# Value products in rounds over a pair of heads, row sums by transposes, in a fused attention and mixture-of-experts kernel

### Which function is being tuned?

```python
# x: (8, 512, 128) f32; 16 heads of 8, latent width 32, 7 experts of width 352
xn = layernorm(x)
q, k, v = heads(xn @ c_attn_w.T + c_attn_b)           # 16 heads
q_lat, k_lat, v_lat = q @ q2l_w.T + q2l_b, k @ kv2l_w.T + kv2l_b, v @ kv2l_w.T + kv2l_b
q_lat, k_lat = rope(q_lat), rope(k_lat)
att = softmax(causal((q_lat @ wqk_w.T + wqk_b) @ k_lat.T * 32 ** -0.5))
y = (att @ v_lat) @ l2o_w.T + l2o_b                    # per head, then joined
attn = y @ cproj_w.T + cproj_b
ffn = weighted(shared_swiglu(xn), swiglu of the best of 7 experts per token)
return x + attn + ffn
```

### What does the change do?

It keeps four steps of `prob` instead of two and does the value products of a pair of heads in four rounds over the next two steps, one key tile per round: a quadrant of `Y` then belongs to one batch and one head, accumulates over all four rounds, and the four matmuls of a round have equal widths. `v_all` holds 9 columns per head (8 values and a one) with no zeros between heads. The row sums come by four transposes of `ysb` with the identity, two steps later than before and one slot earlier, and `sumsel` is gone. The turning of finished rows and the output products move by two steps; the program ends two steps later. SyncE issues the rows of maxima before the loads of `KQ`, and the three latent loads of a group in three steps instead of one.

```diff
-VC = 9
+VB = H + 2
...
-FIRST, LAST = -7, STEPS + 2
+FIRST, LAST = -7, STEPS + 4
...
-            v_all = sb("v_all", [P, NT, VC, VP], F32)
+            v_all = sb("v_all", [P, NT, VB, VW], F32)
...
-                nc.gpsimd.memset(v_all[:], 0.0).then_inc(v_clear, 1)
-                pool.wait_ge(v_clear, 1)
-                v_pairs = v_all[:].rearrange("p t c w -> p (t c) w")
-                nc.gpsimd.memset(v_pairs[:, :, HD:VP:2 * VW], 1.0).then_inc(v_clear, 1)
+                nc.gpsimd.memset(v_all[:, :, :, HD], 1.0).then_inc(v_clear, 1)
...
-    prob = sb("prob", [P, 2, QT, PCOLS], F32)
+    prob = sb("prob", [P, 4, QT, PCOLS], F32)
...
-        pair, part = (n - 18) // H, (n - 18) % H
+        pair, part = (n - 20) // H, (n - 20) % H
...
-        return (n - 3) // 2 if n % 2 == 1 and 3 <= n <= STEPS + 1 else None
+        pair = (n - 5) // 2
+        return pair if n % 2 == 1 and 0 <= pair < STEPS // 2 else None
+
+    def values_of(n):
+
+        pair = n // 2 - 1
+        return pair if 0 <= pair < STEPS // 2 else None
...
             for n in range(FIRST, LAST):
                 G, part = chunk(n)
+                m = n + 1
+                if 0 <= m < STEPS:
+                    sp.wait_ge(mxT_copied, m + 1)
+                    for hl in range(2):
+                        sp.dma_start(KQ[KROWS + hl:KROWS + hl + 1, 1, m % SLOTS, :].bitcast(F32),
+                                     mxT[:, m % 2, hl, :].bitcast(F32)).then_inc(mx_in[m % 2], 16)
                 m = n + 4
...
-                if part == 0 and live(G + 1):
-                    load_latents(G + 1)
+                if part < 3 and live(G + 1):
+                    load_latents(G + 1, part)
...
-                        if i == 0 and n >= 2:
-                            act.wait_ge(pv_done, n - 1)
+                        if i == 0 and n >= 4:
+                            act.wait_ge(pv_done, n // 2 - 1)
...
-            def pv(m, tiles, first, final):
...
+            def value_round(pair, j, first, final):
+
+                batches, head = 2 * pair // H, 2 * pair % H
+                if first:
+                    if pair:
+                        pe.wait_ge(y_copied, pair)
                     else:
                         pe.wait_ge(y_clear, 1)
...
+                    pe.wait_ge(cut_done, 8 * pair + 8)
+                c0 = T - PW[j]
+                for b in range(2):
+                    cell, at = prob_at(b, j)
+                    for hp in range(2):
+                        q = 2 * b + hp
+                        last = nc.tensor.matmul(Y[L * q:L * q + VW, c0:T],
+                                                v_all[:, 2 * QT * batches + QT * b + j, head + hp, :],
+                                                prob[:, (2 * pair + hp) % 4, cell, at:at + PW[j]],
+                                                start=first, stop=final, skip_group_check=True)
...
-                    if slot == 2 and pair is not None:
+                    if slot == 1 and pair is not None:
                         pe.wait_ge(y_copied, pair + 1)
                         m_free()
-                        Z = M[:, 0:2 * YW * QT].rearrange("p (b q c) -> p q b c", b=2, q=QT)
+                        Z = M[:].rearrange("p (b q c) -> p q b c", b=2, q=QT)
                         for q in range(QT):
-                            last = nc.tensor.matmul(Z[:, q], ysb[:, P * q:P * (q + 1)],
-                                                    sumsel.rearrange("p (b c) -> p b c", b=2), start=True, stop=True,
-                                                    skip_group_check=True)
+                            last = nc.tensor.transpose(Z[:, q], ysb[:, P * q:P * (q + 1)], ident)
...
-                    if slot == 0 and 0 <= n - 1 < STEPS:
-                        pv(n - 1, (2, 3), True, False)
-                    if slot == 3 and 0 <= n - 1 < STEPS:
-                        pv(n - 1, (0, 1), False, True)
+                    pair = values_of(n)
+                    if (n % 2, slot) == (0, 1) and pair is not None:
+                        value_round(pair, 2, True, False)
+                    if (n % 2, slot) == (0, 3) and pair is not None:
+                        value_round(pair, 3, False, False)
+                    if (n % 2, slot) == (1, 0) and pair is not None:
+                        value_round(pair, 1, False, False)
+                    if (n % 2, slot) == (1, 2) and pair is not None:
+                        value_round(pair, 0, False, True)
```

More of the change, by code:

```diff
@@ L37 @@
 VW = HD + 1
-YW = 2 * VW
-VP = 3 * VW
-VC = 9
+VB = H + 2
 PW = [T - P * j for j in range(QT)]
@@ L65, in columns @@
     return out, at
-EARLY, EARLY_W = columns(ident=P, wvr=VC * 2 * HD)
+EARLY, EARLY_W = columns(ident=P, wvr=VB * HD)
 FOLD, FOLD_W = columns(oproj=G_PER_PAIR * C, kvT=G_PER_PAIR * C, cprojT=C, cproj_b=C, cbv=C, out_b=1, kvb=1,
@@ L71 @@
 SHARED, SHARED_W = columns(wq1=2 * C, b1=2, w13s=2 * I, w2s=3 * C)
-LATE, LATE_W = columns(cosr=T, sinr=T, mask=T, sumsel=2 * YW, wqk=P, wqk_b=1, lat_b=4)
+LATE, LATE_W = columns(cosr=T, sinr=T, mask=T, wqk=P, wqk_b=1, lat_b=4)
 def packed(table, width, **parts):
@@ L102, in shape_constants @@
     mask[:, T - P:] = np.where(np.arange(P)[None, :] <= np.arange(P)[:, None], 0.0, MASKED)
[L103 to L106, removed]
     r = np.arange(P)
@@ L116, in shape_constants @@
         "sinr": np.tile(sin * sign, (HG, 1)).astype(np.float32),
-        "sumsel": sumsel,
         "tri": (r[:, None] < r[None, :]).astype(np.float32),
@@ L266, in prologue @@
         PROJECT = {(3, 2): 0, (4, 1): 1, (4, 2): 2, (5, 1): 3, (5, 2): 4, (6, 0): 5, (6, 1): 6, (6, 2): 7}
-        XT, VB, HB, QB, SY, FB = bank[0:2], bank[2:4], bank[0:4], bank[4:6], bank[6], bank[7]
+        XT, VBK, HB, QB, SY, FB = bank[0:2], bank[2:4], bank[0:4], bank[4:6], bank[6], bank[7]
         X3 = d["x"].rearrange("(t p) c -> p t c", p=P)
@@ L406, in copy_values @@
                     act.wait_ge(v_ready, j + 1)
[L407 to L410, removed]
+                    act.wait_ge(v_clear, 1)
+                    rows = v_all[:, ts[0]:ts[-1] + 1, :, :].rearrange("p t b w -> p (t b) w")
+                    nc.scalar.copy(rows[:, :, 0:HD], VBK[j % 2][:, 0:len(ts) * VB * HD].rearrange("p (a w) -> p a w", w=HD)
                                    ).then_inc(v_copied, 1)
@@ L503, in values @@
                         for k, t in enumerate(VGROUPS[j]):
-                            w = VC * 2 * HD
-                            last = nc.tensor.matmul(VB[j % 2][:, w * k:w * (k + 1)], xnT[:, P * t:P * (t + 1)], wvr,
+                            w = VB * HD
+                            last = nc.tensor.matmul(VBK[j % 2][:, w * k:w * (k + 1)], xnT[:, P * t:P * (t + 1)], wvr,
                                                     start=True, stop=True, skip_group_check=True)
@@ L715, in clip_logits @@
                     dve.wait_ge(v_copied, len(VGROUPS))
-                    chain(nc.vector.tensor_tensor(lg[:], v_all[:, :, VC - 1, 0:E].rearrange("p t e -> p e t"),
+                    chain(nc.vector.tensor_tensor(lg[:], v_all[:, :, H, 0:E].rearrange("p t e -> p e t"),
                                                   router_b.unsqueeze(2).to_broadcast([P, E, NT]), ALU.add))
@@ L921, in attention @@
     cosr, sinr, mask = late[:, LATE["cosr"]], late[:, LATE["sinr"]], late[:, LATE["mask"]]
-    sumsel, wqk, wqk_b, lat_b = (late[:, LATE["sumsel"]], late[:, LATE["wqk"]], late[:, LATE["wqk_b"]],
-                                 late[:, LATE["lat_b"]])
+    wqk, wqk_b, lat_b = late[:, LATE["wqk"]], late[:, LATE["wqk_b"]], late[:, LATE["lat_b"]]
     S = bank[0:SBANKS]
@@ L976, in _, with load_latents @@
         def _(sp):
-            def load_latents(G):
+            def load_latents(G, r):
                 pair, g = G // G_PER_PAIR, G % G_PER_PAIR
-                if G >= 3:
+                if G >= 3 and r == 0:
                     sp.wait_ge(pa_ready, 8 * (G - 2))
[L982 to L985, removed]
+                sp.dma_start(stk[L * r:L * (r + 1), G % 2, :, :].bitcast(F32),
+                             latent[(0, 0, 1)[r], :, L * g:L * (g + 1), PT * pair:PT * (pair + 1)
+                                    ].rearrange("k i n -> i k n")).then_inc(stk_in[G % 2], 16)
             for n in range(FIRST, LAST):
                 G, part = chunk(n)
+                m = n + 1
[4 more added lines that the diff above has]
+                                     mxT[:, m % 2, hl, :].bitcast(F32)).then_inc(mx_in[m % 2], 16)
                 m = n + 4
@@ L1001, in _ @@
                                      dkq[rows, parts, g % 2, :].bitcast(F32)).then_inc(filled[slot], 16)
[L1002 to L1007, removed]
-                if part == 0 and live(G + 1):
-                    load_latents(G + 1)
-                if n % H == 6 and 0 <= n - H < STEPS:
+                if part < 3 and live(G + 1):
+                    load_latents(G + 1, part)
+                if n % H == 8 and 0 <= n - H < STEPS:
```

(45 more changed lines are left out.)

### What does the profiler show before the change?

One profiled execution on the slowest core, in us unless ns is written; L12 is line 12 of the kernel. 1 busy time (PEld: TensorE's weight loads), 2 busy tenths in 40 slices (PEclk: granted clock), 3 DMA queues, 4 the chain that ended last, 5 costly groups with the idle time before them and its releaser, 6 DMA issues. The chain is left out here.

```text
span 697.1 us, 13300 instructions
## 1 busy us (share of the span) xinstructions
PE 624.9 (90%) x3770; PEld 423.2 (61%) x3770; DVE 488.1 (70%) x1698; ACT 373.9 (54%) x912; POOL 378.6 (54%) x476
## 2 busy tenths in 40 slices
PE   5689998389999999999999999999999995799993
PEld 5567776145555555565565565555655544799993
DVE  5468673378888788788888888878767623566662
ACT  5773343026757657666766666766666663222220
POOL 8001768546666666555765665666553221267765
PEclk9899999559999999999999999999999995799997
DMA  8516864677687677588677597684667433633332
GB/s 271 181 60 198 264 204 143 145 156 164 134 191 166 133 157 167 119 201 183 128 164 164 112 202 173 144 180 100 123 135 167 92 144 93 178 32 28 31 33 23
DMA packets 58118, 99.06 MB, mean 142 GB/s; under 512 B 7072, under 2 KB 36640, under 8 KB 57792
## 3 DMA queue, kind: packets, MB, share of 16 engines
q1 hardware_dynamic: 50384, 89.61, 54.9%
q0 software_dynamic: 7376, 7.55, 6.3%
q10 hardware_dynamic: 288, 1.05, 0.4%
HBM read 27.47 MB, written 19.87 MB: 68 GB/s over the span
## 5 line engine op out<-in xcount | busy, mean ns | idle before, releaser
L1108 ACT ACTIVATE prob<-bank 128x512 f32<-128x512 f32 (+3 forms) x512 | 210.5, 435 | 134.6 <-PE bank L1220 134.2
L1319 DVE CUSTOM_DVE_ANT_0 scratch<-bank,late 128x512 bf16<-128x512 f32 (+3 forms) x512 | 228.6, 489 | 53.8 <-PE bank L1205 47.0
L1080 POOL TENSOR_SCALAR_AFFINE_SELECT prob<-prob 128x256 f32<-128x256 f32 x256 | 103.9, 406 | 178.1 <-ACT prob L1108 176.0
L1205 PE MATMUL bank<-KQ 96*128 96x256 f32 (+2 forms) x512 | 165.0, 397 | 1.9 <-DVE mx L1319 1.0
L1205 PEld LDWEIGHTS bank<-KQ 96*128 96x128 f32 x512 | 86.8, 194 | 104.0 <-issue 62.1
L1220 PE MATMUL bank<-KQ 98*128 98x256 f32 (+2 forms) x512 | 139.5, 347 | 5.4 <-DMA KQ<-mxT 3.7
L1173 PE MATMUL bank<-prob,v_all 128*18 128x256 f32 (+3 forms) x1024 | 107.2, 447 | 0.2 <-ACT ysb L1121 0.2
L1220 PEld LDWEIGHTS bank<-KQ 98*128 98x128 f32 x512 | 88.4, 191 | 24.7 <-DMA KQ<-mxT 6.6
L1412 POOL DMA_INDIRECT out<-ye,token x38 | 59.2, 1557 | 38.4 <-DVE ye L1531 18.5
L1189 PE MATMUL bank<-stk,wl 96*128 96x512 f32 x120 | 53.7, 447 | 14.7 <-PEq L271 7.4
L341 POOL DMA_INDIRECT sorted_x<-xn,pos x32 | 32.5, 1016 | 51.6 <-DVEq L796 42.8
(11 more groups left out here) (170 smaller groups left out, 1000.3 us busy)
## 6 DMA issues: line engine op xcount, KB each, us to landing
KQ<-dkq SPq DMA_DIRECT2D x192, 256.0 KB, 4.2
stk<-latent SPq DMA_DIRECT2D x48, 256.0 KB, 4.3
latent<-qkH SPq DMA_DIRECT2D x8, 512.0 KB, 2.8
latent<-qkL SPq DMA_DIRECT2D x8, 512.0 KB, 4.1
x<-in_x SPq DMA_DIRECT2D x12, 256.0 KB, 4.5
sorted_x<-pad_sb POOLq DMA_DIRECT2D x10, 260.0 KB, 5.2
xs<-sorted_x SPq DMA_DIRECT2D x5, 520.0 KB, 9.1
dkq<-in_w SPq DMA_DIRECT2D x1, 2464.0 KB, 9.3
```

Source lines behind the costliest of these rows:

```text
L1080: nc.gpsimd.affine_select(out=diag, in_=diag, compare_op=ALU.is_ge, fill=0.0, base=0, pattern=[[0, 2], [1, P]], channel_multiplier=-1).the ...
L1108: nc.scalar.activation(prob[:, n % 2, cell, at:at + PW[j]], ST[i % 2][:, lo - q0:T - q0], ACT.Exp, scale=SCALE).then_inc(exp_done, 1)
L1205: nc.tensor.matmul(S[k % SBANKS][:, 0:w], KQ[0:KROWS, 1, m % SLOTS, T * b + P * q:T * b + P * (q + 1)], KQ[0:KROWS, 0, m % SLOTS, T * b:T ...
L1319: nc.vector.tensor_tensor_reduce(scratch[:, i % 2, 0:w], S[k % SBANKS][:, 0:w], mask[:, T - w:T], 1.0, MASKED, ALU.add, ALU.max, mx[:, m % ...
```

### What were the times without the change?

| | before |
|---|---|
| measured | 696.32 us (696.3 to 699.43) |
| profiled execution | 698.83 us, span 697.1 us |
| TensorE busy | 624.9 us (90%) |
| VectorE busy | 488.1 us (70%) |
| ScalarE busy | 373.9 us (54%) |
| GpSimd busy | 378.6 us (54%) |
| mean granted TensorE clock | 0.942 of full speed |

### What was expected?

TensorE was taken to bound the kernel, with VectorE next. Value products (13.5 us) and row sums (13.8 us) were to save 27 us together, with 4 us coming back, giving 673 us, range 666 to 687.

### What happened to the run time?

The edit cost 1.4% of the run time.

The changed kernel took 705.96 us (median of 10 runs, 703.16 to 712.73) against 697.55 us of the kernel before beside it (10 runs, 693.17 to 705.37): a ratio of 1.014, 95% interval 1.01 to 1.018. The changed kernel is slower, where 673 us was forecast. The profiled execution took 708.7 us, its span 706.9 us.

A forecast was written before the change was run, and what follows sets the result against it.

The forecast's parts named there:

- The earlier issue of the maxima can remove little.: SyncE's order of issue: maxima earlier, with spread latent loads, saves little, as the wait on that transfer is 3.1 us in 320.
- The price of the value products: TensorE's value products: four equal-width rounds take 2.60 us a pair of heads instead of 3.02, 13.5 us less over 32 pairs.
- the rival rule, the sum of the columns: Value products on TensorE: group time follows summed columns, no gain; with 0.4 us wait a step, 708 us; slower given 0.04.
- The price of the row sums: Row sums on TensorE: four transposes take 0.60 us a pair instead of 1.03, 0.43 us less, 13.8 us in all.
- A step of 6.0 us: One head of two batches: the step falls from 6.4 to 6.0 us with TensorE's work, as long as VectorE keeps up.
- An average of 88% for VectorE: VectorE, 5.25 us of work a step, would be busy 88% at 6.0 us a step.
- I take 4 us for both: Time coming back: more waits of VectorE and neighbours, plus the last pair's rounds after the last exponential, 4 us together.
- the spreading: Latent loads issued over three steps: expected, with the earlier maxima, to remove little.

### Why was the prediction wrong?

**Main cause.** The kernel became 1.4% slower because SyncE now issues the rows of maxima before the KQ loads, the transfers that bring keys and queries from the buffer `dkq`. The KQ loads then wait for the maxima of their step and are issued 4 to 5 us later relative to the steps of TensorE; once in four steps ScalarE must wait until they have landed before it may overwrite `dkq` (17.4 us in 13 waits, none before), and its exponentials and TensorE stand behind it. With that order alone undone the changed kernel took 689.13 us, a ratio to the kernel before of 0.9895 instead of 1.014. That order alone, put into the kernel before, made it 3.5% slower (719.2 us).

**"The earlier issue of the maxima can remove little."** This is the step that failed: the prediction put the new order of issue at nothing, and it cost 17 us here and 24 us in the kernel before. The prediction looked at what the move could save, the 3.1 us for which TensorE waited on the maxima's transfer, and not at what it pushes back. In the kernel before, the KQ loads used SyncE's idle time before the maxima existed; the moved wait ended that. The prediction also took each transfer's reader as its only dependent. The writer of the buffer that a transfer reads from depends on it too, and here it was the first to come late: the loads were for a step four steps ahead, so the side that receives them had slack. The side that gives them had 9.8 us from issue to overwriting before, and after it the loads were 1.4 us too late at the same place.

**The price of the value products.** Right: four rounds of equal widths were to take 2.60 us a pair of heads instead of 3.02, and took 2.63. Here four matmuls on four quadrants cost what the widest costs (0.97 us for a widest of 512 columns both before and after); by the rival rule, the sum of the columns, it would have stayed at 3.02. That rival's forecast, 708 us, lies close to the 706 us measured, but by luck: its rule for the columns did not hold, and the order of issue is not in it.

**The price of the row sums.** Right in direction and a little small: 0.36 us instead of 0.89 from start to next start, so 0.53 us saved a pair where 0.43 was forecast. The forecast divided busy times (1.03 and 0.60 us), which hold the overlap with the next group.

**A step of 6.0 us.** Half right. The forecast let every us of TensorE's work come off the time as long as VectorE kept up on average. Odd steps that wait for nothing take 5.87 to 5.96 us. The even ones, in which TensorE has no value round between slots 0 and 1, take 6.3 to 6.5, because it runs into VectorE's maxima (13.9 us of idle time, 0.5 before). With the KQ loads first, a clean pair in the second half of attention takes about 12.3 us against 12.9 before: 0.6 us saved of the 0.92 us by which TensorE's own work fell. From step 5 to step 53 the distances that cover odd steps lost 12.2 us together and those that cover even steps 0.2 us. An average of 88% for VectorE hid that its work falls in bunches. With a round moved into that place as well the wait fell to 0.5 us, yet the time (686.74 us, ratio 0.9857) was not told apart from that without it.

**"I take 4 us for both" as what comes back.** Far too little. Three things were missing from it. The loads are one: a step moves 768 KB of KQ whatever its length, and the latents of a group besides. With the KQ loads first and the latent loads together again the kernel took 704.59 us instead of 689.13, so the gain hangs on the spreading that the prediction held for nothing. The second is the load of the residual rows, which the shift by two steps puts beside the latent loads, and where most of these 15 us stood. In the timeline of the changed kernel,

```profile
334.39 1.38 SPq L976 DMA_DIRECT2D stk<-latent  x1
...
335.82 1.39 SPq L1012 DMA_DIRECT2D xres<-out  x1
...
337.25 1.43 SPq L986 DMA_DIRECT2D KQ<-mxT  x2
...
345.67 1.01 PE L1211 MATMUL bank<-KQ 98*128 98x512 f32 x2 [4.53 <-DMA KQ<-mxT]
```

the 8 KB of maxima issued at 337.25 release TensorE only at 345.67, 8.4 us later, behind the 768 KB of the two loads issued just before on the same queue. The Trainium skill, DMA: Bandwidth & Descriptors, section "Queues, rings and completion order", says that on each DMA engine descriptors are consumed in ring order; these rows fit that.

The third is the clock. The stretches around an earlier gap and around that one, in the changed kernel (us, busy time of TensorE, its weight loads, VectorE, ScalarE and GpSimd; granted clock, DMA share, GB/s):

```profile
180.00:190.00 10.00, 8.41 (x45) 5.29 (x46) 7.48 (x28) 5.60 (x15) 5.23 (x9) 0.92 0.82 185
190.00:200.00 10.00, 10.00 (x45) 5.44 (x47) 4.59 (x17) 4.87 (x13) 4.83 (x7) 0.57 0.39 81
340.00:344.00 4.00, 1.14 (x12) 0.42 (x10) 1.97 (x7) 1.28 (x4) 2.53 (x3) 1.00 1.11 229
344.00:350.00 6.00, 4.33 (x17) 2.35 (x18) 1.19 (x5) 1.42 (x5) 1.64 (x2) 0.61 0.27 64
```

TensorE is fully busy from 190 to 200 us and gets through 45 matmul records, where the same stretch of the kernel before, at full clock, has 66: most of it ran at 1.2 instead of 2.4 GHz. Ten of the 63 distances from step to step had such a part, 85.1 us together, against 2 of 12.1 us before. At 5.9 us each they would be 59 us, so by this estimate gaps and half clock cost about 26 us there. This is also why TensorE's busy time fell by only 13.9 us, though its work at full clock fell by 0.92 us a pair, 29 us in all; with the KQ loads first it fell by 26.2 us. The Trainium skill, TensorE: Matmul & The Clock Gate, section "What's actually happening", puts it so: "the default state is throttled, and activity releases the throttle". The trace agrees in that each half-clocked stretch within attention stands behind idle time of TensorE (1.23 us of it ahead of the one at 190). Not each gap was followed by one: with the KQ loads first TensorE stood for 1.74 us at 331.5, and the granted clock from 300 to 400 us was 1.00.

**What stays open.** With the order undone the gain is 1.05%, not the 3.4% forecast. The trace shows bunched maxima, the residual load beside the latents and, at the ends of attention, 4.4 us more than before. They were not added up to the missing part. With the first value round moved a slot earlier the ratio was 0.986, with the residual rows loaded two steps later 0.985, both within the interval of the kernel without these moves, and both together weren't tried. Why the new order of issue cost more in the kernel before than in the changed one is open as well.

### What carries over to other kernels?

Before a transfer is moved in an issuing engine's order, ask which wait it carries along and what stands behind it in that order, and ask not only who reads what the delayed transfer brings but who is waiting to overwrite what it reads from. Here it was worth 17 to 24 us that the issuing engine met the wait that ends early first and the one that ends late behind it, although the late one's data is more urgent. When work on the bounding engine shrinks, transfers per step don't: a small urgent transfer can then stand behind large ones, and a gap of the matmul engine can cost more in the clock than it did in idle time. And a saving on the bounding engine comes off the time only in the steps where its next neighbour has the data ready; look at it step by step, not by the average.

### What did the runs show of the hardware that was not expected?

- In the changed kernel TensorE was idle for 1.6 us between 180 and 190 us, 1.2 us of it in one gap, and some 10 us at half clock followed. In the kernel before with only the order of issue changed, three steps took 9.0 to 10.1 us instead of 6.4, with gaps of 0.7 to 1.2 us in them or just ahead. With the changed kernel and the old order a gap of 1.74 us was not followed by a lower clock.
- Two rows of maxima, 4 KB each, took 8.4 us from issue to use behind 768 KB on the same queue (337.25 to 345.67).
- A busy TensorE is not a working one: with the value rounds moved to slots 0 and 3 of both steps, odd steps with 0.02 us of idle time at full granted clock took 6.5 us where the changed kernel's took 5.9. Why is not shown; it may be that the records of matmuls that stand together cover the wait of the second.
